# A mixture-of-experts decoder layer: the last batch's rows moved behind place 32, with six block steps among the stages

## What was changed

Rows of the first three batches whose place in their expert is below 32 go to a block region of their own in the scratch tensor. Before the last batch is placed, the places of an expert that has fewer than 32 rows are lifted to 32 ("lift"), and the lifted count is what the slots are counted from. The block rows are thus complete after three batches; steps 0 to 5 of the block pass become stages of the list (`quad_*`), and steps 6 and 7 stay behind it. The list is in another order, and the matmuls that only keep TensorE busy are fewer and placed elsewhere. The minus ones, 3 x 4096 bf16 for each of two tiles, are written as 3 x 2048 f32, one tile by VectorE and one by GpSimd behind its first normalisation.

```diff
-WARM = (14, 14, 10)
-FIRST_WARM = 72
-QUAD_LOADS = ((0, 2), (2, 4), (4, 8), (8, 12), (12, 16))
+EARLY = 6
+FIRST_WARM = 96
+MINUS_ONES = struct.unpack("f", struct.pack("I", 0xBF80BF80))[0]
+QUAD_LOADS = ((0, 4), (4, 8), (8, 12), (12, 16))
...
+sh_mul.3.3 quad_turn.0 tiles quad_turn.1 quad_up.0 quad_silu.0 quad_hidden.0 sh_down.3 send.7.1 send.7.2 quad_turn.2 quad_turn_h.0 quad_up.1
...
-    MAX_SLOTS = E + (PAIRS - E * (QUAD + 1)) // SLOT
+    MAX_SLOTS = E + (PAIRS - TOP * QUAD) // SLOT
...
-        rows_dram = nc.dram_tensor("rows_scratch", (E * N, ROW), F32, kind="Internal").ap()
+        rows_dram = nc.dram_tensor("rows_scratch", (E * (N + QUAD), ROW), F32, kind="Internal").ap()
...
+            sp.wait_ge(pv_done, B * NG)
+            for i in range(2):
+                sp.wait_ge(row_sent[i], 16 * (NT - TB) * TOP // 2)
+            for g, (n0, n1) in enumerate(QUAD_LOADS):
+                for part_of in range(4):
+                    sp.dma_start(quad_rows[part_of * QUAD:(part_of + 1) * QUAD, n0:n1, :], quads[part_of, :, n0:n1, :]) \
+                        .then_inc(quad_here[g], 16)
             for i in range(2):
                 sp.wait_ge(row_sent[i], 16 * NT * TOP // 2)
-            for g in range(2):
-                load_quads(sp, g, range(2))
-            load_quads(sp, 2, range(4))
...
+                    if k == B - 1:
+                        pe.wait_ge(lift_ok, 1)
+                        pe.matmul(b[:, 0:TB * E], ones_b[:, :], lift_b[:, :].unsqueeze(1).to_broadcast([P, TB, E]), start=False, stop=False,
+                                  skip_group_check=True)
...
                     for T in range(NT):
-                        ins = pe.matmul(b[0:E, 0:1], chose[:, T, :], ones_b[:, 0:1], start=T == 0, stop=T == NT - 1)
+                        pe.matmul(b[0:E, 0:1], chose[:, T, :], ones_b[:, 0:1], start=T == 0, stop=False)
+                    ins = pe.matmul(b[0:E, 0:1], lift_b[:, :], ones_b[:, 0:1], start=False, stop=True)
...
+            V.memset(minus_rows(0), MINUS_ONES).then_inc(minus_ok, 1)
...
+                elif stage == "lift":
+                    b = misc_wait(eng, s)
+                    then(V.tensor_scalar(b[:, E:2 * E], b[:, 0:E], -1.0 / P, float(QUAD) / P, ALU.mult, ALU.add))
+                    then(V.tensor_scalar(lift_b[:, :], b[:, E:2 * E], 0.0, None, ALU.max))
...
-            for st in stacks:
-                then(G.memset(st[96:99, 1, :, :], -1.0))
...
+                    if s == ("ln1_stats", 0):
+                        eng.wait_ge(rstd_ok, norm)
+                        then(G.memset(minus_rows(1), MINUS_ONES))
+                        eng.sem_inc(minus_ok, 1)
...
+                elif stage == "quad_send":
+                    n, = a
+                    for u in units(("quad_down", n // 2)):
+                        misc_kept(eng, u)
+                    scatter(n, quad_rows[:, n, D + 1:ROW].bitcast(I32))
```

More of the change, by code:

```diff
@@ L8 @@
+import struct
 from contextlib import ExitStack
@@ L48 @@
[L48 to L51, removed]
@@ L64 @@
[L64 to L67, removed]
@@ L68 @@
[L68 to L79, removed]
@@ new lines @@
+probs.2.3 o_turn.1 probs.2.4 rank.0 causal.2.0 top_max.0 scores.3.0 causal.2.1 ctx_turn.2 positions.0 wo.1 wo_add.1 ln2_stats.1 scores.3.1
+probs.2.5 scores.3.2 sh_up.0.0 sh_silu.0.0 causal.2.2 ln2_apply.1 sh_up.0.1 fill.0 sh_silu.0.1 sh_mul.0.0 ctx_qk.2 router_exp.0 scores.3.3
+pv.2.0 probs.2.6 send.0.0 sh_mul.0.1 fill.1 scores.3.4 send.0.1 send.0.2 scores.3.5 sh_up.0.2 scores.3.6 scores.3.7 probs.2.7 exp_hot.0
+probs.2.8 sh_silu.0.2 pick.0 ctx_turn.3 sh_up.0.3 energy.2 sh_mul.0.2 scores.3.8 sh_silu.0.3 scores.3.9 ln2_turn.1 send.0.3 probs.2.9
@@ new lines @@
+causal.2.3 scores.3.10 causal.2.4 energy_max.2 scores.3.11 sh_mul.0.3 energy_exp.2 xattn.1 xattn_add.1 send.1.0 ln3_stats.1 probs.2.10
+scores.3.12 probs.2.11 pv.2.1 att_scale.2 choose.0 ln3_apply.1 sh_down.0 probs.2.12 causal.2.5 probs.2.13 scores.3.13 ln3_turn.1 scores.3.14
+send.1.1 probs.2.14 scores.3.15 probs.2.15 causal.2.6 router.1 causal.2.7 pv.2.2 pv.2.3 m_parts.3 top.1 m_turn.3 o_back.2.0 o_back.2.1
+send.1.2 ctx_qk.3 top_max.1 o_turn.2 router_exp.1 probs.3.0 probs.3.1 send.1.3 att_turn.2 wo.2 hot.1 probs.3.2 probs.3.3 probs.3.4 fill.2
@@ new lines @@
+causal.3.0 exp_hot.1 wo_add.2 causal.3.1 rank.1 probs.3.5 ln2_stats.2 causal.3.2 positions.1 probs.3.6 ln2_apply.2 pv.3.0 send.2.0 probs.3.7
+choose.1 energy.3 send.2.1 causal.3.3 ln2_turn.2 energy_max.3 send.2.2 probs.3.8 probs.3.9 energy_exp.3 fill.3 causal.3.4 xattn.2 probs.3.10
+probs.3.11 xattn_add.2 pv.3.1 probs.3.12 send.2.3 ln3_stats.2 probs.3.13 causal.3.5 probs.3.14 causal.3.6 probs.3.15 ln3_apply.2 causal.3.7
+sh_up.1.0 sh_silu.1.0 sh_mul.1.0 pv.3.2 pv.3.3 ln3_turn.2 send.3.0 pick.1 o_back.3.0 send.3.1 o_back.3.1 fill.4 router.2 top.2 sh_up.1.1
@@ new lines @@
+o_turn.3 sh_silu.1.1 sh_up.1.2 sh_mul.1.1 wo.3 hot.2 sh_silu.1.2 att_scale.3 sh_mul.1.2 sh_up.1.3 wo_add.3 rank.2 sh_silu.1.3 send.3.2
+ln2_stats.3 send.3.3 ln2_apply.3 sh_mul.1.3 top_max.2 positions.2 fill.5 send.4.0 pick.2 send.4.1 send.4.2 att_turn.3 router_exp.2 sh_down.1
+exp_hot.2 ln2_turn.3 sh_up.2.0 xattn.3 sh_up.2.1 send.4.3 sh_silu.2.0 sh_up.2.2 xattn_add.3 sh_silu.2.1 ln3_stats.3 send.5.0 sh_mul.2.0
+send.5.1 sh_mul.2.1 choose.2 send.5.2 sh_up.2.3 ln3_apply.3 send.5.3 sh_silu.2.2 sh_silu.2.3 fill.6 ln3_turn.3 sh_mul.2.2 sh_mul.2.3 lift
@@ new lines @@
+router.3 top.3 top_max.3 hot.3 sh_down.2 rank.3 pick.3 positions.3 sh_up.3.0 router_exp.3 exp_hot.3 counts sh_silu.3.0 fill.7 send.6.0
+send.6.1 sh_up.3.1 sh_mul.3.0 sh_silu.3.1 sh_up.3.2 send.6.2 send.6.3 send.7.0 sh_mul.3.1 spans sh_up.3.3 sh_silu.3.2 sh_mul.3.2 sh_silu.3.3
+sh_mul.3.3 quad_turn.0 tiles quad_turn.1 quad_up.0 quad_silu.0 quad_hidden.0 sh_down.3 send.7.1 send.7.2 quad_turn.2 quad_turn_h.0 quad_up.1
+send.7.3 quad_silu.1 quad_down.0 quad_hidden.1 quad_up.2 quad_turn_h.1 quad_turn.3 quad_silu.2 quad_down.1 quad_send.0 quad_up.3
@@ L94, with units @@
            "o_back", "o_turn", "wo", "ln2_turn", "xattn", "ln3_turn", "router", "pv", "sh_up", "sh_down", "rank", "counts", "spans",
-           "tiles")
+           "tiles", "lift", "quad_turn_h", "quad_down")
 IDLE_WORK = {
[L99 to L102, removed]
+    ("stack", 0, 1, 0, 0): 7, ("scores", 0, 0): 11, ("scores", 0, 6): 5, ("scores", 0, 10): 5, ("m_turn", 0): 5, ("stack", 1, 1, 1,
+    1): 8, ("probs", 0, 0): 6, ("scores", 1, 2): 4, ("router", 0): 4, ("o_back", 2, 0): 5, ("o_turn", 2): 6, ("probs", 3, 4): 6,
+    ("ln2_turn", 2): 4, ("probs", 3, 14): 7, ("o_back", 3, 0): 6, ("router", 3): 8, ("quad_up", 0): 4, ("quad_turn_h", 4): 6,
+    ("quad_turn_h", 5): 6, ("quad_down", 5): 7}
+def units(s):
+    return [(*s, h) for h in range(2)] if s[0] == "quad_down" else [s]
 def decoder_layer(nc, x, ctx, wq, wk, wv, wo, xwq, xbq, xwk, xbk, rw, rb, wg, wu, wd, swg, swu, swd, out):
@@ L127, in decoder_layer @@
     NORM = {s[0][:3] + str(s[1]): i for i, s in enumerate([s for s in ORDER if s[0].endswith("_stats")])}
-    MISC = {s: i for i, s in enumerate([s for s in ORDER if s[0] in IN_MISC])}
+    MISC = {u: i for i, u in enumerate([u for s in ORDER if s[0] in IN_MISC for u in units(s)])}
     with ExitStack() as stack:
@@ L329, in misc_wait, with misc_kept @@
             return misc[i % MISC_BANKS]
+        def misc_kept(eng, s):
+            i = MISC[s]
+            eng.wait_ge(misc_free[i % MISC_BANKS], i // MISC_BANKS + 1)
         def full(s):
@@ L344, in key_blocks @@
             return (v[:, 1::-1, :], v[:, 2, :]) if h % 2 == 0 else (v[:, 1:3, :], v[:, 0, :])
[L346 to L352, removed]
+        quads = rows_dram[E * N:E * (N + QUAD), :].rearrange("(n x s) d -> x s n d", x=4, s=QUAD)
         block = stack.enter_context(nc.Block())
@@ L486, in keep_busy @@
                 if n:
-                    b = misc_take(pe, next(u for u in ORDER[at:] if u in MISC))
+                    b = misc_take(pe, next(u for v in ORDER[at:] for u in units(v) if u in MISC))
                     for _ in range(n):
                         pe.matmul(b[:, 0:P], spare, spare, start=True, stop=True, skip_group_check=True)
+            xt_b, gu_b = score_banks, prob_banks
+            quarters = [slice(x * QUAD, (x + 1) * QUAD) for x in range(4)]
+            halves = [slice(x * SLOT, (x + 1) * SLOT) for x in range(2)]
@@ new lines, in turn_rows, with up @@
+            def turn_rows(s, rows):
+                for m in range(2):
+                    data = rows[:, m, 0:D].rearrange("p (m c) -> p c m", c=DC)
+                    for c in range(DC):
+                        ins = pe.transpose(xt_b[s % 2][:, (2 * m + c) * P:(2 * m + c + 1) * P], data[:, c, :], ident[:, :])
+                ins.then_inc(turned, 1)
+            def up(s, here, rows_of, weights):
+                pe.wait_ge(xt_here, here)
+                for m in range(2):
+                    for c in range(DC):
+                        for x, rows in enumerate(rows_of):
```

(242 more changed lines are left out.)

123 lines of the change are left out of this document (58 added, 65 removed).

## The computation

```python
x = x + attn(layernorm(x))                          # 16 heads, causal
x = x + xattn(layernorm(x), ctx)                    # mixes the 256 features of each batch
h = layernorm(x).reshape(1024, 256)
logits = h @ router_w                               # 64 experts
idx = top_k(logits + router_bias, 4)
w = softmax(logits)[idx]; w = w / w.sum()
routed = sum over the 4 of  w * (silu(h @ wg[e]) * (h @ wu[e])) @ wd[e]
shared = sum over 2 of (silu(h @ swg) * (h @ swu)) @ swd
return x + routed + shared
```

## Baseline

| what | value |
|---|---|
| median of three runs | 313.79 us |
| profiled execution | 313.5 us, span 311.6 us |
| TensorE matmul busy | 274.9 us (88%) |
| VectorE busy | 203.6 us (65%) |
| ScalarE busy | 156.8 us (50%) |
| GpSimd busy | 139.2 us (45%) |
| granted TensorE clock, mean | 0.978 |

### Its profile

The page is one execution under the profiler, slowest core; times in us unless marked ns, Lnnn a source line. Parts: engine busy times, 40 slices in busy tenths (PEclk is TensorE's granted clock), DMA queues, the critical chain, the costliest instruction groups (busy, mean ns, idle before and its releaser), DMA issues.

```text
span 311.6 us, 8740 instructions
## 1 busy us (share of the span) xinstructions
PE 274.9 (88%) x3086; PEld 217.2 (70%) x3086; DVE 203.6 (65%) x602; ACT 156.8 (50%) x396; POOL 139.2 (45%) x187
## 2 busy tenths in 40 slices
PE   7298998999999999998989997989389999997774
PEld 6168576668767887787659886867267777775753
DVE  4057797787789888776667758566235887782162
ACT  1225145676777658865883533301224787875000
POOL 8413113261262125653882264740516677777200
PEclk9789999999999999999999999999879999999999
DMA  7800592780463005730871284239975444531494
GB/s 239 279 2 2 116 159 20 137 138 5 134 179 114 5 14 163 237 114 21 188 185 53 68 205 135 75 112 265 236 212 155 144 144 133 148 94 68 164 378 138
DMA packets 48886, 41.91 MB, mean 134 GB/s; under 512 B 4851, under 2 KB 45764, under 8 KB 48844
## 3 DMA queue, kind: packets, MB, share of 16 engines
q1 hardware_dynamic: 42240, 30.98, 39.2%
q0 software_dynamic: 3840, 8.43, 8.0%
q10 hardware_dynamic: 2764, 1.94, 2.7%
HBM read 27.54 MB, written 15.79 MB: 139 GB/s over the span
## 4 chain that ended last, share of the span: by engine, by line
PE 50%; DVE 19%; DMA 11%; issue 8%; POOL 5%; ACT 3%; SPq 1%; DVEq 1%; ACTq 1%; POOLq 0%
PE ps_p L741 6%; PE ps_m L678 5%; PE ps_m L667 4%; PE ps_s L732 4%; PE ps_m L511 4%; DMA sb_attention_or_down<-rows_scratch 4%; DMA sb_gate_up<-y_scratch 4%; PE ps_m L470 3%; PE ps_m L761 3%; DVE sb_attention_or_down L1220 2%; DVE sb_m_raw L1229 2%; POOL sb_attention_or_down L1546 2%; PE ps_s L547 2%; PE ps_m L749 2%; DMA rows_scratch<-sb_gate_up,sb_pos_i 2%
## 5 line engine op out<-in xcount | busy, mean ns | idle before, releaser
L1620 POOL DMA_INDIRECT rows_scratch<-sb_gate_up,sb_pos_i x32 | 32.7, 1023 | 18.7 <-issue 7.5
L1229 DVE TENSOR_REDUCE sb_m_raw<-ps_s 128x3 f32<-128x384 f32 x64 | 33.1, 551 | 10.9 <-PE ps_s L550 9.1
L1628 POOL DMA_INDIRECT y_scratch<-sb_flat,sb_pair_i x32 | 31.9, 998 | 9.8 <-issue 8.2
L943 ACT ACTIVATE sb_attention_or_down<-ps_p 128x384 f32<-128x384 f32 x64 | 29.2, 487 | 7.6 <-PE ps_p L570 4.3
L1611 POOL TENSOR_SCALAR_AFFINE_SELECT sb_attention_or_down<-sb_attention_or_down 128x512 f32<-128x512 f32 x32 | 20.4, 648 | 16.6 <-ACT sb_attention_or_down L943 16.4
L1628 POOL DMA_INDIRECT y_scratch<-sb_flat,sb_attention_or_down x16 | 15.9, 994 | 25.7 <-ACT sb_flat L1059 23.0
L1578 POOL TENSOR_TENSOR sb_rstd<-sb_mv,sb_neg_half 128x2 f32<-128x2 f32 x12 | 8.5, 711 | 41.3 <-DVE sb_mv L1166 41.1
L732 PE MATMUL ps_s<-sb_ident,sb_attention_or_down 128*128 128x128 f32 x96 | 18.1, 313 | 7.1 <-DMA sb_attention_or_down<-rows_scratch 6.6
L489 PE MATMUL ps_m<-sb_ident 128*128 128x128 bf16 x296 | 21.3, 227 | 3.4 <-POOLq L1535 1.6
L1431 DVE COPY sb_attention_or_down<-ps_s 128x512 f32<-128x512 f32 x24 | 16.6, 691 | 11.4 <-PE ps_s L732 10.1
L489 PEld LDWEIGHTS ps_m<-sb_ident 128*128 128x128 bf16 x296 | 18.7, 102 | 4.9 <-POOLq L1535 1.6
(11 more groups left out here) (221 smaller groups left out, 706.0 us busy)
## 6 DMA issues: line engine op xcount, KB each, us to landing
sb_attention_or_down<-rows_scratch SPq DMA_DIRECT2D x68, 64.5 KB, 2.9
rows_scratch<-sb_gate_up SPq DMA_DIRECT2D x4, 1032.0 KB, 12.5
sb_gate_up<-in_L_ffn_wg SPq DMA_DIRECT2D x8, 512.0 KB, 4.6
sb_gate_up<-in_L_ffn_wu SPq DMA_DIRECT2D x8, 512.0 KB, 4.2
sb_attention_or_down<-in_L_ffn_wd SPq DMA_DIRECT2D x8, 512.0 KB, 5.4
sb_gate_up<-y_scratch SPq DMA_DIRECT2D x8, 512.0 KB, 7.7
sb_attention_or_down<-rows_scratch ACTq DMA_DIRECT2D x8, 129.0 KB
sb_xres<-in_x SPq DMA_DIRECT2D x4, 256.0 KB, 5.5
```

What stands on the lines that cost most here:

```text
L943: A.activation(pt[:, h % PT_SLOTS, :], prob_banks[n % 2][:, 0:3 * P], ACT.Exp, scale=SCALE).then_inc(probs_used, 1)
L1229: V.reduce_max(m_raw[:, h, :], score_banks[n % 2][:, 0:3 * P].rearrange("p (a b) -> p a b", a=3), AX.X) \
L1620: G.indirect_dma_start(rows_dram, bass.IndirectOffsetOnAxis(pos_i[:, n:n + 1], 0), fills[:, T % 2, kk, :], None) \
L1628: G.indirect_dma_start(y_dram, bass.IndirectOffsetOnAxis(places, 0), y_out[:, j % Y_SLOTS, :], None, bounds_check=bound, oob_is_err=False) ...
```

## Expected

GpSimd's sends were taken to pace the tail: first send at 211.8, plus 63 x 1.30 with a third pass, gives 293.7, 4.3 us later than before; 313.8 + 4.3 is about 318.0 us, range 309 to 322.

## On the chip

Run time went up by 7.5%.

The changed kernel takes 336.84 us (median of four runs, 335.47 to 338.37), against 313.8 before: ratio 1.075, 95% interval 1.068 to 1.082. The forecast was 318.0 with a range of 309 to 322, so the direction came out and the size did not. The profiled execution took 335.77 us, its span is 334.0 against 311.6.

What follows compares the result with a forecast made beforehand.

Steps and rivals of the forecast that it cites:

- the passes become three: Loop passes of the tail: over 64 slots needed unless the last batch misses many experts; 16 more sends, 4.3 us later than before.
- The way to the other side: Loop passes: enough experts get no row of the last batch, two passes hold, about 297.4 us; faster by over 1% 0.18.
- the sends on GpSimd, 1.30 us apart, pace the passes: Tail from the first send of results: GpSimd's sends set the pace, 1.30 us each; three passes end at 293.7.
- 16 us would be won without a third pass: Tail with two passes: 48 sends without a gap end at 272.9 instead of 289.35, 16 us sooner.
- The first send: Start of the tail: first send of results near 211.8 instead of 219.34, by 3.8 of head, 1.1 idle, 2.6 warming matmuls.
- the warming matmuls: In front of the first block steps: 2.6 us of them go, part of the first send's earlier time.
- the 16 block sends: Block part of the tail: 16 sends paced by GpSimd, counted at 1.30 us each with no gap.
- 3.8 us of the start carry to the end: Head: minus ones split over two engines behind GpSimd's first normalisation free about 3.8 us, kept because TensorE is near saturated.
- the tail behind the last send stays as it was: After the last send: taken as unchanged without being said, as the last send's 4.3 us delay is added straight to 313.8.

## Review

### Why the prediction had the direction and missed the size

**The main cause of the measured loss is the third loop pass, and the lifted count makes it.** With the lift left out of the count of rows alone, the rest of the change in place (rows in slots past the count stay out of the output), the changed kernel makes two passes and takes 311.01 us; with it, 336.84. The kernel before, made to run a third pass on empty slots, takes 337.37 against 313.53. So the pass costs 25.8 us in the changed kernel and 23.8 in the old one, and the loss of 23.0 is that pass; the rest of the change is worth about 3 us (0.991 of before without the pass).

Of the 18.8 us by which the forecast of 318.0 fell short, 5.0 are the price of the pass (25.8 for 20.8), and 13.6 are a gain that did not come (311.0 for 297.4 with two passes). The failed step below lies behind both; the stall over the row maxima, further down, may have a part of up to 4.8 in the second.

**That the passes become three** was forecast as the likeliest case, from two rows: the last two sends of the old kernel moved nothing, so 57 to 60 of 64 slots were in use; and an expert whose rows fitted into its 32 places got a slot of its own as soon as the last batch's rows began at place 32. The trace after has 48 sends of slots instead of 32, and the eight from 301.18 on move nothing: a pass is run whole, also where half of its slots are empty. This step held. The way to the other side, two passes at about 297 us, did not occur; and where two passes were brought about, they gave 311.01 and not 297.

**That the sends on GpSimd, 1.30 us apart, pace the passes: this step failed.** It put a third pass at 16 x 1.30 = 20.8 us and the last send at 293.7; the last send came at 310.87, 17.2 us later. What paces the tail is SyncE, which issues the loads of the slots' rows: four loads and the fetch of their addresses cost it 3.28 us for an undisturbed tile step, and TensorE and GpSimd need only 2.6. In the changed kernel SyncE issues from 215.18 to 298.41, never idle for more than 0.35 us: 24 steps in 83.2 us. With two passes it needs 57.6 us. The difference, 25.7 us, is the price of the pass. With one load of each step cut in two, the bytes unchanged, the loads take 96.2 us and the kernel 350.43 (a single run), 13.6 more.

Where SyncE paces the end, the last send comes 12.2 to 12.5 us after its last load: 298.41 and 310.87 in the changed kernel, 275.93 and 288.27 with two passes, 314.46 and 326.62 with the cut load. In the old kernel the loads were done at 274.27, 15.1 us before the last send at 289.35, and no wait for rows shows in TensorE's waits of its passes. That lead of under 3 us hid SyncE; a third pass in the old kernel uses it up (300.66 and 313.04). The 1.30 us was the right rate of the old passes, but in their chain, up to 268 us, it is TensorE that stands there, busy 10.00 of 10 us from 240 to 250, and not the sends. In the changed kernel the passes begin 8.2 us earlier (240.80 for 248.95), SyncE's loads only 2.5 (215.18 for 217.71): the lead is used up near 268 us, in the second pass already, and from there the sends come in pairs 2.8 to 3.8 us apart.

The Trainium skill, "DMA: Bandwidth & Descriptors", section "Issuing engines are not separate DMA queues", says that the time a sequencer takes to initiate a DMA is usually small relative to the DMA. Here it is the smaller part of each load, 0.65 us beside 2.19 from issue to landing, but 96 of them in a row are the 83.2 us that the tail waits for.

**That 16 us would be won without a third pass** failed with the same step: the two-pass kernel's last send stood at 288.3 and not at 272.9. The rows of slots can be loaded only when the last batch has been sent, so block steps that run earlier do not let SyncE start earlier: with two passes it began at 218.37, and at 217.71 in the old kernel. What the block steps gained turned into 6.7 us of waits for rows. The first send itself was 1.3 us late (213.14 for 211.8; the warming matmuls stood on the old chain with 2.3 us and not 2.6), and the 16 block sends took 27.7 us to the first slot send and not 20.8; why they did was not tried, but SyncE's loads ran on meanwhile.

**That 3.8 us of the start carry to the end: mis-sized at the start, and wrong on the way.** The first projection began at 9.62 us instead of 14.57, so 4.95 were freed. But at the first probabilities of the first batch only 1.4 were left (51.93 for 53.34). Before that point the new list issues three of the writes that fill the scratch tensor with empty rows, 1.03 MB each, and the old one two. The 24 KB of row maxima that these probabilities need took 9.49 us beside the third, TensorE idled 7.8 us, and its granted clock fell to 0.50. With the third write and those after it put later the transfer takes 2.85 us, the probabilities begin at 46.03, and the kernel takes 332.0 us instead of 336.84. The forecast did not look at what these writes share with the maxima. Whether the writes held the maxima up themselves, or through a load of 128 KB that ScalarE had issued ahead of them (14.5 us to landing, 6.1 with the writes put later), is not shown. The Trainium skill, same page and section, says that DMAs started by different engines run on the same 16 DMA engines and interleave. The trace agrees: the writes are SyncE's, the maxima ScalarE's, and the small transfer's time fell to a third when the writes moved.

**That the tail behind the last send stays as it was** held within 0.9 us: 334.0 - 310.87 = 23.1 against 311.6 - 289.35 = 22.3.

### What to carry to other kernels

Where a loop runs in whole passes over a counted number of slots, ask first whether the change moves the count over a pass border: here 4 to 7 free slots decided 25 us. When a pass is added, take its price from the engine that has the longest work per step, the issuing queue included, and not from the one that paces the present passes: a queue with a lead costs nothing until the lead is used up. The same queue bounds what an earlier start elsewhere can win: here a lead of under 3 us stood against a forecast gain of 16. And before large writes are moved earlier, look for the small transfer that somebody waits for in the same microseconds.

### What the runs showed of the hardware

SyncE issued loads at an address from a register every 0.65 us (0.47 us each and 0.18 between); with one of the four loads of a step cut in two, an undisturbed step took 3.77 us instead of 3.28, for the same bytes. A 24 KB transfer took 2.85 us with the DMA engines at a share of 0.24, and 9.49 us with them full. GpSimd's fill of three partitions took 3.51 us for 4096 bf16 elements (7.07 for two) and 1.80 us for the same bytes as 2048 f32; VectorE took 1.76 us for the latter.
